# A first pair of expert tiles listed from three groups and computed unsplit ahead of the pair loop

**Profiler page.** One profiled execution on the slowest core, in us unless ns is written; L12 is line 12 of the kernel. 1 busy time (PEld: TensorE's weight loads), 2 busy tenths in 40 slices (PEclk: granted clock), 3 DMA queues, 4 the chain that ended last, 5 costly groups with the idle time before them and its releaser, 6 DMA issues.

```text
span 414.6 us, 9501 instructions
## 1 busy us (share of the span) xinstructions
PE 398.7 (96%) x2936; PEld 358.2 (86%) x2936; DVE 336.3 (81%) x756; ACT 290.2 (70%) x585; POOL 236.3 (57%) x271
## 2 busy tenths in 40 slices
PE   8999898988999999999999999999999999999993
PEld 4788666447999999999999999999999999999992
DVE  6679999966887888887788888788888878888873
ACT  2499995375777767677777767776777777676772
POOL 8017576746365556666655657655566655566663
PEclk9999999999999999999999999999999999999998
DMA  6996457826677777433433343433334434333343
GB/s 219 357 369 222 156 186 233 277 98 228 208 156 169 166 177 165 95 59 58 71 64 51 51 61 54 64 72 57 51 51 64 59 56 77 51 51 55 62 66 56
DMA packets 34644, 50.25 MB, mean 121 GB/s; under 512 B 3865, under 2 KB 26042, under 8 KB 34618
## 3 DMA queue, kind: packets, MB, share of 16 engines
q0 software_dynamic: 13440, 19.19, 27.6%
q1 hardware_dynamic: 19834, 29.84, 22.4%
q10 hardware_dynamic: 1344, 0.92, 0.8%
HBM read 32.24 MB, written 17.70 MB: 120 GB/s over the span
## 4 chain that ended last, share of the span: by engine, by line
PE 79%; DVE 12%; DMA 2%; issue 2%; ACT 2%; POOL 1%; POOLq 1%; DVEq 0%; SPq 0%; ACTq 0%
PE GT L1272 23%; PE UP L1272 23%; PE Y L1299 15%; PE Y L1301 8%; PE XT L1262 4%; DVE xg L903 3%; PE S L1144 2%; DMA xt<-xn_rows,idx 2%; DVE at_low L851 1%; ACT ex L601 1%; POOL xt L498 1%; PE O L1190 1%; DVE at_low L861 1%; PE L L1252 1%; DMA kr<-in_ctx_rows 1%
## 5 line engine op out<-in xcount | busy, mean ns | idle before, releaser
L510 POOL DMA_INDIRECT out_rows<-y,idx x68 | 112.7, 1657 | 109.5 <-DVE y L1087 96.1
L1049 DVE TENSOR_TENSOR gu<-raw,gu 128x1024 fp32r<-128x1024 f32 x70 | 86.0, 1228 | 47.8 <-ACT gu L648 41.5
L1272 PE MATMUL GT<-xtT,gu 128*128 128x256 f32 x828 | 113.4, 286 | 0.0
L1272 PE MATMUL UP<-xtT,gu 128*128 128x256 f32 x828 | 110.4, 283 | 0.0
L1272 PEld LDWEIGHTS UP<-xtT,gu 128*128 128x128 f32 x828 | 104.2, 191 | 1.8
L1272 PEld LDWEIGHTS GT<-xtT,gu 128*128 128x128 f32 x828 | 103.8, 191 | 0.1
L1299 PE MATMUL Y<-dn,hT 128*128 128x512 f32 x272 | 97.7, 399 | 0.0
L498 POOL DMA_INDIRECT xt<-xn_rows,idx x74 | 77.4, 1046 | 27.4 <-issue 21.9
L648 ACT CAST gu<-raw 128x1024 fp32r x68 | 71.0, 1044 | 30.0 <-PE UP L1272 27.8
L1301 PE MATMUL Y<-dn,hT 128*128 128x256 f32 x272 | 76.5, 281 | 0.0
L1299 PEld LDWEIGHTS Y<-dn,hT 128*128 128x128 f32 x272 | 51.3, 188 | 11.0
(11 more groups left out here) (174 smaller groups left out, 436.2 us busy)
## 6 DMA issues: line engine op xcount, KB each, us to landing
raw<-in_weights SPq DMA_DIRECT2D x32, 384.0 KB, 4.0
xn_rows<-pay SPq DMA_DIRECT2D x8, 528.0 KB, 3.2
xTg<-in_xT SPq DMA_DIRECT2D x8, 512.0 KB, 11.0
xg<-in_x SPq DMA_DIRECT2D x8, 512.0 KB, 10.4
out_rows<-xg SPq DMA_DIRECT2D x8, 512.0 KB, 3.3
xt<-xn_rows,idx POOLq DMA_INDIRECT x74, 2.8
out_rows<-y,idx POOLq DMA_INDIRECT x68, 3.9
ctxT_sb<-in_ctxT ACTq DMA_DIRECT2D x1, 308.0 KB, 9.5
```

The source lines that it names most:

```text
L510: gp.indirect_dma_start(out=out, out_offset=bass.IndirectOffsetOnAxis(ap=idx[:, 2 * j + t:2 * j + t + 1], axis=0), in_=y[:, j % 2, t, :], ...
L1049: return tt(out=out, in0=whole, in1=high.bitcast(F32), op=ALU.subtract)
L1272: last = mm(bank[:, h * PT:(h + 1) * PT], gu[:, pw, q, c, w, h * P:(h + 1) * P], xtT[:, b, px, c], start=(h == 0 and c == 0 and n == 0), s ...
```

**Timings so far.**

- median of 3 runs: 416.25 us (415.91 to 420.01)
- the profiled execution: 416.36 us
- its span, first to last instruction: 414.6 us
- granted TensorE clock, mean: 0.995
- PE busy: 398.7 us, 96% of the span
- DVE, ACT, POOL busy: 336.3, 290.2, 236.3 us

**Task.**

```python
x = x + tanh(g_xattn[0]) * xattn(layernorm(x), ctx, ctx, lens, lens, W, b)   # 77 keys a batch
# feed-forward: 8 experts, hidden width 512, the best 2 of each token
logits  = xf @ router_w.T                      # xf = layernorm(x), 4096 rows
top_w, top_i = lax.top_k(softmax(logits), 2);  top_w = top_w / sum(top_w)
h = silu(xf @ w_gate[e].T) * (xf @ w_up[e].T)
y = h @ w_down[e].T                            # for each expert e that a token chose
x = x + tanh(g_ffn[0]) * sum over the chosen e of top_w[e] * y[e]
```

**Patch.** A first pair, always of expert 0, is listed from the choices of groups 0 to 2 (`FIRST = 3`). The first 256 places of expert 0 are its own: the ranks of the groups from 3 on and the counts are shifted by 256 less the choices found (`skip`). PE makes the small list in step 4, POOL gathers its two tiles after group 4, PE transposes them in step 6, ACT copies them to `first_xT`. Gate and up are unsplit 4-byte products on TensorE in place of filler behind the last steps, down is computed behind the large list; ACT alone weighs the result. `xn_rows` gets its 128 pad rows in the middle, so the first gather reads its first part only, and `idx_out` holds the output rows apart from `idx`. The pairs' loop runs from pair 1. Expert 0's weights are loaded right behind the `x` loads, expert 1's in groups 4 and 5. UP moves by one PSUM bank and Y by one, so that `L` stays free of them. There is room for 80 tiles instead of 78.

The diff, cut (declarations, index arithmetic and moved function bodies left out):

```diff
-PAIRS = (TOPK * N - NE) // PT + NE
+PAIRS = (TOPK * N + PT - NE) // PT + NE
+FIRST = 3
+FIRST_UNITS = FIRST * CU
...
+        pb("list_bank", [P, 512], es)
         UP = pb("UP", [P, 2, 512], es)
...
         def each_pair(eng, turn):
-            with eng.Fori(0, LEAST // XR) as i:
+            with eng.Fori(0, (LEAST - 1) // XR) as i:
                 carried = None
-                for s in range(XR):
-                    carried = turn(XR * i + s, s, i, carried)
+                for s in range(1, XR + 1):
+                    carried = turn(XR * i + s, s % XR, i + s // XR, carried)
+            carried = None
+            for j in range(1 + (LEAST - 1) // XR * XR, LEAST):
+                carried = turn(j, j % XR, j // XR, carried)
...
# SP
+            for halves in (x_high, x_low, gu_high[0], gu_high[1], gu_low[0], gu_low[1], dn_high, dn_low):
+                sp.sem_inc(halves, 1)
+            sp.sem_inc(hid_high, 2)
+            sp.sem_inc(y_half, 2)
...
                 load_x(g)
+            load_weights(0, range(PARTS))
...
-                if k >= GROUPS // 2:
-                    e, part = divmod(PARTS // 2 * (k - GROUPS // 2), PARTS)
-                    load_weights(e, range(part, part + PARTS // 2))
+                if GROUPS // 2 <= k < GROUPS // 2 + 2:
+                    part = PARTS // 2 * (k - GROUPS // 2)
+                    load_weights(1, range(part, part + PARTS // 2))
...
# POOL
                 weighed(k)
+                if k == FIRST + 1:
+                    pool.wait_ge(first_idx_ready, 1)
+                    pool.wait_ge(pads_stored, 16)
+                    pool.wait_ge(xn_stored[0], 16 * ((FIRST + 1) // 2))
+                    pool.wait_ge(xn_stored[1], 16 * ((FIRST + 1) // 2))
+                    for t in range(2):
+                        gather_first(t)
...
-            for j in range(AHEAD):
+            for j in range(1, AHEAD):
                 for t in range(2):
                     gather(j, t)
             pool.wait_ge(tables_ready, 1)
+            pool.wait_ge(idx_out_ready, 1)
...
# ACT
                 inverse_sqrt(n)
+                if n == GROUPS:
+                    act.wait_ge(xT_ready, 1)
+                    nc.scalar.copy(first_xT[:], XT[:]).then_inc(first_xT_copied, 1)
...
+            nc.scalar.preload_act_table_set("silu_and_others")
+            for q in range(2):
+                silu(0, q)
             act.wait_ge(places_ready, GROUPS)
...
-            nc.scalar.preload_act_table_set("silu_and_others")
             act.wait_ge(tables_ready, 1)
...
             for q in range(2):
-                nc.scalar.copy(gu[:, 0, q], gate_up_of(e, q)).then_inc(gu_high[q], 1)
-            tile_highs(0, 0)
-            nc.scalar.copy(dn[:, 0, 0], down_of(e)).then_inc(dn_high, 1)
-            silu(0, 0)
+                cut_gate_up(1, e, q)
             tile_highs(1, 1)
+            cut_down(1, e, 1)
+            for t in range(2):
+                act.wait_ge(down_ready, t + 1 + DOWN0)
+                nc.scalar.mul(y[:, 0, t], Y[:, t, 0:D], xt[:, t, CW:CW + 1]).then_inc(y_ready, 1)
+            silu(1, 0)
+            tile_highs(2, 0)
...
# DVE
                 at_lows(behind, 0, 2)
+                if k == FIRST + 2:
+                    empty = first_empty()
...
                     masked = low_bits(k - 1, ranked)
+                    if k == FIRST:
+                        skipped_places()
+                        placed = first_columns(ranked)
                     at_lows(behind, 6, 8)
+                    if k == FIRST:
+                        first_columns_hot(placed)
+                    if k == FIRST + 2:
+                        first_places(empty)
...
+            gate_up(0, 0)
             dve.wait_ge(list_ready, 1)
...
             tt(out=idx[:], in0=size[:], in1=none[:], op=ALU.add).then_inc(idx_ready, 1)
+            gate_up(0, 1)
...
# PE
+            def first_half(bank, q, w):
+                for h in range(2):
+                    for c in range(DC):
+                        last = mm(bank[:, h * PT:(h + 1) * PT], gate_up_of(0, q)[:, c, w, h * P:(h + 1) * P],
+                                  first_xT[:, c], start=(h == 0 and c == 0), stop=(c == DC - 1), skip_group_check=True)
+                return last
...
-                if k > 0:
+                if k == GROUPS - 2:
+                    first_transposes()
+                elif k > 0:
                     keep_busy(3, ET)
                 if k + 2 < GROUPS:
                     transpose_exp(k + 2)
+                if k == FIRST + 1:
+                    first_list()
+                if k == FIRST - 1:
+                    first_count()
                 ranks(k)
                 if k + 4 < GROUPS:
                     scores(k + 4)
-                else:
+                elif k < GROUPS - 2:
                     keep_busy(9, W)
                 if k + 2 < BATCH:
                     values(k + 2)
-                if k >= BATCH - 1:
+                if BATCH - 1 <= k < GROUPS - 2:
                     keep_busy(2, W)
-            keep_busy(22, W)
+            pe.wait_ge(first_xT_copied, 1)
+            pe.wait_ge(raw_loaded, 16 * PARTS)
+            for q in range(2):
+                first_half(GT[:, q], q, 0).then_inc(gate_ready, 1)
+            pe.wait_ge(rows_added, GROUPS * G)
+            first_half(UP[:, 0], 0, 1).then_inc(up_ready, 1)
+            keep_busy(4, W)
             pe.wait_ge(picks_ready, GROUPS)
...
             ranks(GROUPS - 1)
-            keep_busy(13, W)
+            first_half(UP[:, 1], 1, 1).then_inc(up_ready, 1)
+            keep_busy(9, W)
...
             last.then_inc(list_ready, 1)
-            keep_busy(26, W)
+            for q in range(2):
+                first_down(q)
+            keep_busy(13, GT[:, 1])
...
-            pe.wait_ge(tile_loaded[0], 32)
-            for t in range(2):
-                for c in range(DC):
-                    last = nc.tensor.transpose(XT[:, c, t * P:(t + 1) * P], xt[:, t, c * P:(c + 1) * P], ident[:])
-            last.then_inc(xT_ready, 1)
-            keep_busy(5, W)
-            gate(0, 0, 0)
-            up(0, 0, 0)
             transpose_pair(1, 1, 0)
+            keep_busy(5, GT[:, 1])
+            gate(1, 1, 0)
+            up(1, 1, 0)
+            transpose_pair(2, 2, 0)
```

More of the change, by code:

```diff
@@ L77, in moe_flamingo @@
         idx = sb("idx", [P, TILES], I32)
+        idx_out = sb("idx_out", [P, TILES], I32)
         over = ExitStack()
@@ L510, in add @@
                 gp.indirect_dma_start(
-                    out=out, out_offset=bass.IndirectOffsetOnAxis(ap=idx[:, 2 * j + t:2 * j + t + 1], axis=0),
+                    out=out, out_offset=bass.IndirectOffsetOnAxis(ap=idx_out[:, 2 * j + t:2 * j + t + 1], axis=0),
                     in_=y[:, j % 2, t, :], in_offset=None, compute_op=ALU.add).then_inc(y_added, 16)
@@ L714, in turn @@
                     e = weights_of(j)
-                if behind > 1 and s < XR - 1:
+                if behind > 1 and s > 0:
                     e2 = weights_of(j + 2)
@@ L1201, in ranks, with first_list, first_count, first_transposes @@
                 mm(to, tri[:], picks[:, k], start=False, stop=True).then_inc(ranks_ready, 1)
+            def first_list():
+                pe.wait_ge(first_hot, 1)
+                pe.wait_ge(low_ready, FIRST)
+                for u in range(FIRST_UNITS):
+                    mm(L[:, FIRST_LIST:FIRST_LIST + 2], at_low[:, u // 2, :, u % 2], first_at[:, u],
+                       start=(u == 0), stop=(u == FIRST_UNITS - 1))
+            def first_count():
+                to = L[:, FIRST_COUNT:FIRST_COUNT + 1]
+                pe.wait_ge(picks_ready, FIRST)
+                mm(to, ones[:], carry[:, FIRST - 1, 0:1], start=True, stop=False)
+                for t in range(G):
+                    mm(to, ones[:], picks[:, FIRST - 1, t, 0:1], start=False, stop=(t == G - 1))
+            def first_transposes():
+                pe.wait_ge(tile_loaded[0], 32)
+                for t in range(2):
+                    for c in range(DC):
+                        last = nc.tensor.transpose(XT[:, c, t * P:(t + 1) * P], xt[:, t, c * P:(c + 1) * P], ident[:])
+                last.then_inc(xT_ready, 1)
+            def first_half(bank, q, w):
+                for h in range(2):
+                    for c in range(DC):
+                        last = mm(bank[:, h * PT:(h + 1) * PT], gate_up_of(0, q)[:, c, w, h * P:(h + 1) * P],
+                                  first_xT[:, c], start=(h == 0 and c == 0), stop=(c == DC - 1), skip_group_check=True)
+                return last
+            def first_down(q):
+                pe.wait_ge(hid_ready, q + 1 + HID0)
+                for t in range(2):
+                    for c in range(2):
+                        last = mm(Y[:, t, 0:D], hid[:, q, c, t * P:(t + 1) * P], down_of(0)[:, q, c * D:(c + 1) * D],
+                                  start=(q == 0 and c == 0), stop=(q == 1 and c == 1))
+                    if q == 1:
```

(1 more changed line is left out.)

135 lines of the change are left out of this document (97 added, 38 removed).

**After the run.** Change in run time: -1.6%.

| | before | after |
|---|---|---|
| median, first measurement | 416.08 us (415.71 to 420.01) | 410.18 us (407.82 to 412.59) |
| ratio, first measurement | | 0.9841, interval 0.9803 to 0.9879 |
| second measurement, another chip | 416.62 us (415.79 to 418.76) | 411.84 us (409.18 to 412.93), ratio 0.9863 (0.9829 to 0.9897) |
| profiled execution, its span | 416.36, 414.6 us | 411.54, 409.8 us |
| mean granted clock of it | 0.995 | 0.983 |

The change saves 1.4 to 1.6%.

A forecast was written before the change was run, and what follows sets the result against it. Bound: a front of about 103 us, mostly DVE's chain, then PE's train of 9.02 us turns. -9.02 + 0.65 + 0.75 + 0.1 + 0.1 = -7.42, from 416.36 to 408.9 us; range 407.3 to 412.0.

The forecast's parts named there:

- The turn: Train of pairs on PE: pair 0 leaves it, 33 turns of 9.02 us remain, a gain of 9.02 us.
- late first gathers: Rival, POOL's gathers after group 4: slow issues or landing delay picks(5) and attention; 410.7, up to 412 us; chance 0.14.
- The turn did not grow: Rival, train: moved banks and loop lengthen each turn; 0.35 us a turn would give 420.5; chance 0.07 with the clock.
- SP's start: Start of SP's queue: ten more semaphore increments ahead of the first DMA cost 0.65 us, bounds 0.4 and 0.8.
- DVE in the groups: Groups 3 and 5: six small DVE operations cost 0.55 + 0.2 = 0.75 us, bounds 0.48 and 1.2.
- ACT's copy and the wider list: Copy ahead of exp_gap(6): 0.1 us, bounds 0 and 0.9; list and `at_tile` with 80 columns for 78: 0.1 us.
- Covers: Small list, first gathers, unsplit products, and DVE and ACT work behind the list: hidden by existing waits or fillers, cost 0.
- The forecast that PE comes 0.2 late behind the list: Behind the list: down products and 13 fillers, 6.7 us, make PE 0.2 late; the third tile's wait takes it back.
- PE's 0.79 us of waiting for the third tile stays.: Start of the train: PE's wait for the third tile, 0.79 us, was taken to stay as before.
- the clock, as a rival: Rival: fillers removed at three places lower PE's clock; one turn at the lower level costs about 9 us, 418; 0.07 with turn.

The follow-up runs named there:

- With 35 pairs: Changed kernel with FIRST = 2 in place of 3, so expert 0 needs four pairs and one turn is put back: 419.57 us, ratio 1.0072.
- the pair of runs that differ in nothing else: Changed kernel with ten fillers for three in step 3, 408.71 us; the same with the ten new SP increments moved behind the x loads, 407.46 us.
- the undisturbed front: Profile of the changed kernel with ten fillers for three in step 3 and the ten new SP increments behind the x loads: 407.46 us, ratio 0.9779.
- with ten fillers: Changed kernel with ten fillers in place of three in PE's step 3, nothing else changed: 408.71 us, ratio 0.9809.
- the kernel before with fillers: Kernel before the change, with ten fillers in place of three in step 3: 416.24 us, ratio 0.9976.
- with copies: Kernel before the change, with three small dependent copies added on DVE in group 3: 417.82 us, ratio 1.0016.
- the run with the hold: Changed kernel, ten step-3 fillers, ten increments moved, nine fillers for thirteen before pair 1's transposes, weights of experts 2 and 3 held until third tile landed: 407.38 us.

**Why the prediction was right, and where not.**

The forecast was 408.9 us, the measurements 410.18 and 411.84, in the stated range of 407.3 to 412.0. The turn is right by its mechanism. That both medians lie in the range is in part luck: its upper part was made for late first gathers, which did not come, and what lifted the times was the clock, which the prediction had at 418 and at other places. Executions that keep their clock lie up to 1.1 us under the forecast (407.82), those that lose it up to 4.0 above (412.93): two misses in opposite directions.

**The turn: right.** 31 turns in 279.80 us (forecast 9.02 a turn). With 35 pairs the kernel is no faster than before, so without it there is no gain. The turn did not grow.

**SP's start: right in size, by another path.** The chain starts with an `xT` load in place of the keys (1.71 us, forecast 1.75). Five profiled executions with the ten increments ahead have the first `add_rows` of group 1 at 30.51 to 30.92, eight without them at 29.93 to 30.27: 0.70 between the means, for 0.65. In the pair of runs that differ in nothing else it is 0.54 there (30.51, 29.97) and 0.43 at the list (86.68, 86.25).

**DVE in the groups: right in sum.** 0.57 + 0.08 = 0.65 for 0.75. (The rows called group 3 in the earlier trace rows are group 4's by their lines; the operations repeat in each group, so the price was the same.)

**ACT's copy and the wider list: 0.1 each, not separated.** From group 6's `add_rows` to the list it is 18.93 us for 18.70 before, 0.23 more. The list itself, forecast to grow by 2.5%, took 2.97 for 3.08 us.

**Covers: all held.** The products fit, and the gathers start 4.23 us behind the start of the list (94.38), for 4.33 before. That the first gathers would be late did not happen: in the undisturbed front their second issue ended at 67.01, POOL's picks(5) began at 67.03 (forecast 66.84), and PE took up the tile at 72.52 right behind attention(7). The forecast that PE comes 0.2 late behind the list did not hold: it took 9.24 us from the list to pair 1's transposes, for 9.41 before, where 0.73 were waiting.

**Missed: "PE's 0.79 us of waiting for the third tile stays."** In the changed kernel and with ten fillers PE does not wait for it. The wait belonged to the one execution that was read, not to the kernel: its sixth issue began 0.06 us into a subtraction of DVE's, took 1.98 us and landed after 6.6. From the start of the list to the closing UP block it took 23.04 us there; in the profiles of the kernel before with fillers and with copies, which have no such wait, it took 22.53 and 21.39, and the changed kernel, with and without ten fillers, takes 21.97 and 22.23. So the +0.18 of the table, where the list is 1.25 late, is measured against a long stretch; against the kernel before with fillers (107.98, list at 85.45) the closing block comes 0.67 later. The sum took a wait that varies between executions as fixed. With ten fillers, then, the list is late by 1.25, and 0.17 and 0.90 us are saved behind it. So the span shrinks by 8.6 us where 7.4 were forecast, and four executions with a clock of 0.994 or more and the start unchanged (one of the changed kernel, three with ten fillers) lie at 407.82 to 408.48.

**Missed: the clock, as a rival (0.07 together with the turn) and at three other places.** The prediction looked for it where fillers are taken out, at a price of a turn (418). It came mainly where no filler was taken out, behind 0.6 us of added DVE work, at 2 to 5 us, and in most executions. Over the six versions with ten fillers in step 3 and a start no earlier than that of the kernel before, one of 40 executions has a mean clock of 0.985 or less; without these fillers it is 6 of 10 of the changed kernel and 12 of 58 of the kernel before. I argued that 81.0 to 88.5 keeps its clock with 1.5 us without PE; that row is not of step 3, and PE's work around the gap is another there. Nor does the new stream have more work at each place where fillers went: in step 6 the transposes take 0.60 us for the fillers' 0.81, and one profiled execution lost its clock there (74.48, the run with the hold). The sum ought to have held a term for it, since the edit's 0.55 us is on the chain that PE waits for there.

The Trainium skill, page "TensorE: Matmul & The Clock Gate", section "What's actually happening", says that the throttled clock is the default, that activity releases it, and that at a kernel's start the point of change differs from run to run of one kernel. The second fits the fillers, which kept the clock; as to the third, the runs differ too, at drops in the middle: the changed kernel ran at mean clocks between 0.979 and 0.997. The first no run here shows.

What stays open: why one execution drops and another with the same standstill doesn't.

**What to carry to other kernels.**

Work added to an engine that TensorE waits for costs its own time and lengthens TensorE's standstill: look up that standstill in the timeline, stage by stage, and put filler there in the same edit. Where several waits stand one behind the other on the way to the bound, a delay ahead of them is not a sum: work out which wait shrinks by it, and look in more than one execution whether the wait is there at all. With such a kernel, read the granted clock of every execution before its time.

**What the runs showed of the hardware.**

- With a standstill of TensorE of 1.6 us in step 3 (1.62 and 1.59 in its two profiles), two of the changed kernel's ten executions had a mean clock above 0.990; where fillers took the place of the standstill in the kernel before, twelve of twelve had 0.994 or more. The length alone doesn't decide: one execution with 1.77 us kept a clock of 1.00, others fell to 0.50 to 0.52 behind 1.31, 1.15 and 1.08 us.
- An earlier start made the kernel slower: keys 0.9 us earlier, a small load on ACT's queue landing 9.20 us after its issue instead of 5.0, clock 0.52 between 16.0 and 24.5 us, median 3 us higher.
- A semaphore increment on SP takes about 0.06 us (ten of them: first DMA at 1.71 instead of 1.12), and ten of them in front of the loads cost 0.70 us at group 1 and 0.43 at the list.
- The sixth gather, issued just ahead of eight weight loads, lands after 4.2 to 4.7 us where its issue takes 0.95 us, after 6.07 where it takes 1.62, and with that long issue but the loads held back after 3.53 at most.
- A gather issue on POOL that begins inside a 1.2 us subtraction on DVE ends 0.81 to 0.90 us after the subtraction (ten of ten issues in three traces).
